# Moving the routed tiles into the middle of the graph steps of a two-layer adjacency and expert kernel

### Which function is being tuned?

```python
x = x + _L0_gnn_ref(_layernorm(x), adj, ...)   # softmax(q . (adj @ k)) * v, softmax over a graph's nodes
x = x + _L0_ffn_ref(_layernorm(x), ...)        # all 8 experts of 256x256, gated per node
x = x + _L1_gnn_ref(_layernorm(x), adj, ...)   # three layers: adj @ (x @ W) + b, relu after two of them
x = x + _L1_ffn_ref(_layernorm(x), ...)

def _L1_ffn_ref(x, expert_weights, expert_indices, w1, w2):   # w1 (8, 256, 1024), w2 (8, 1024, 256)
    x_flat = x.reshape(-1, 256)[:2048]         # in effect: T = 2048 routed tokens, two experts for each
    order = jnp.argsort(expert_indices.reshape(-1))
    xg = x_flat[order // 2]
    for e in range(8):
        h = gelu(xg @ w1[e]); y = where(bin == e, h @ w2[e], y)
    return zeros.at[order // 2].add(w * y)
```

### What does the change do?

- The 23 tiles run after the step of graph 21 (`BEFORE` = 22) instead of after graph 63. The steps of graphs 22 to 63 follow them.
- The gathers and sums of the 16 graphs (`COMBINE` = 26) are spread over steps 26 to 57, one graph in two steps: two gathers on GpSimd and two operations of 256 columns on VectorE.
- The tokens are scattered straight from the finished tile `xo` in steps 3 to 18, one graph a step, with no read back.
- Weights of the routed tiles have their own SBUF (`msplit`). To make room, values (128 KB a graph) and turned adjacency (64 KB a graph) are written to DRAM in the first stage and read back in each step; ScalarE's copy of the adjacency (`take_adj`) goes.

```diff
+    vd = nc.dram_tensor("values", [B, P, D], F32)
+    td = nc.dram_tensor("turned_adj", [B, P, P], F32)
...
+        v_st = [sb(f"v_st{i}", [P, D], F32, phase1) for i in range(4)]
+        adjT_st = [sb(f"adjT_st{i}", [P, P], F32, phase1) for i in range(4)]
...
+        vin = [sb(f"vin{i}", [P, D]) for i in range(2)]
...
-        v_all = sb("v_all", [P, B * D], F32, early)
-        adjT_all = sb("adjT_all", [P, B * P], F32, early)
...
+        msplit = sb("msplit", [P, 4 * KD * F], F32R, late)
...
+        BEFORE = TT + 6
+        COMBINE = BEFORE + 4
...
+            def stash(g):
+                sp.wait_ge(sem("adjT_kept"), g.n + 1)
+                sp.dma_start(td[bass.ds(g.n, 1)].rearrange("o p d -> (o p) d"), adjT_st[g.slot][:, :]).then_inc(
+                    sem(f"stashed{g.slot}"), 16)
+                sp.wait_ge(sem("v_kept"), g.n + 1)
+                sp.dma_start(vd[bass.ds(g.n, 1)].rearrange("o p d -> (o p) d"), v_st[g.slot][:, :]).then_inc(
+                    sem(f"stashed{g.slot}"), 16)
...
+            def load_and_stash(g):
+                load1(g)
+                if not isinstance(g.n, int) or g.n >= 3:
+                    stash(g.plus(-3))
...
             def load2(g):
                 wait_from(sp, sem("x1_ready"), g.n - 1)
+                sp.dma_start(vin[g.par][:, :], vd[bass.ds(g.n, 1)].rearrange("o p d -> (o p) d")).then_inc(
+                    sem(f"x_in{g.par}"), 16)
                 sp.dma_start(xin[g.par][:, :], x[bass.ds(g.n, 1)].rearrange("o p d -> (o p) d")).then_inc(
                     sem(f"x_in{g.par}"), 16)
+
+            def load_adj(g):
+                wait_from(sp, sem("agg2_done"), g.n - 1)
+                sp.dma_start(adjTs[g.par][:, :], td[bass.ds(g.n, 1)].rearrange("o p d -> (o p) d")).then_inc(
+                    sem(f"adjT_in{g.par}"), 16)
 
             def store(g):
                 sp.wait_ge(sem("x3_ready"), g.n + 1)
                 sp.dma_start(out[bass.ds(g.n, 1)].rearrange("o p d -> (o p) d"), xo[g.par][:, :]).then_inc(
...
+            def step(g, load=True):
+                if not isinstance(g.n, int) or g.n >= 3:
+                    store(g.plus(-3))
+                if load:
+                    load2(g.plus(4))
+                load_adj(g)
...
+            for n in range(2):
+                load2(Graph(n, 0, n))
+                load_adj(Graph(n, 0, n))
...
+            second_pair(step)
+            pairs_of_graphs(sp, step, 4, BEFORE - 4)
+            step(Graph(BEFORE - 4, BEFORE // 2 - 2, 0))
             sp.wait_ge(sem("scattered"), 16 * TOP * TT)
-            sp.wait_ge(sem("pv_ready"), B)
             load_rows(0)
-            store(Graph(B - 3, B // 2 - 2, 1))
+            step(Graph(BEFORE - 3, BEFORE // 2 - 2, 1))
             load_w1(1)
+            step(Graph(BEFORE - 2, BEFORE // 2 - 1, 0))
             load_rows(1)
-            store(Graph(B - 2, B // 2 - 1, 0))
...
             steps_of_tiles(sp, tile_step)
             store_tile(Graph(TILES - 2, (TILES - 2) // 2, (TILES - 2) % 2))
+            step(Graph(BEFORE, BEFORE // 2, 0))
             store_tile(Graph(TILES - 1, (TILES - 1) // 2, (TILES - 1) % 2))
-
...
+            def pair_and_sum(half):
+                t = half - COMBINE // 2
+                g = Graph(half * 2, half, 0)
+                load_x3(t)
+                step(g)
+                step(g.plus(1))
+                store_sum(t)
+
+            with sp.Fori(COMBINE // 2, COMBINE // 2 + TT) as half:
+                pair_and_sum(half)
+            pairs_of_graphs(sp, step, COMBINE + 2 * TT, B - 4)
...
+                if summed is not None:
+                    gather(summed)
                 if b2:
                     split_agg(2, g.plus(-2))
                 if nx2:
                     norm_rstd(pool, LNA, "c", g.n + 2)
...
-            def route(c):
-
-                own_wait(pool, (sem("scattered"), c * (16 * TOP)))
-                pool.dma_start(sx[:, :], out[bass.ds(c, 1)].rearrange("o p d -> (o p) d")).then_inc(
-                    sem("sx_in"), 16)
-                nc.gpsimd.tensor_copy(sidx[:, :], slot_i[:, bass.ds(c * TOP, TOP)]).then_inc(sem("sidx_ready"), 1)
-
-            def scatter(c):
-                own_wait(pool, (sem("sx_in"), (c + 1) * 16), (sem("sidx_ready"), c + 1))
+            def scatter(g):
+
+                own_wait(pool, (sem("scattered"), g.n * (16 * TOP)))
+                nc.gpsimd.tensor_copy(sidx[:, :], slot_i[:, bass.ds(g.n * TOP, TOP)]).then_inc(sem("sidx_ready"), 1)
+                own_wait(pool, (sem("x3_ready"), g.n + 1), (sem("sidx_ready"), g.n + 1))
                 for k in range(TOP):
                     nc.gpsimd.indirect_dma_start(
                         out=xg[:, :], out_offset=bass.IndirectOffsetOnAxis(ap=sidx[:, k:k + 1], axis=0),
-                        in_=sx[:, :], in_offset=None).then_inc(sem("scattered"), 16)
...
+                        in_=xo[g.par][:, :], in_offset=None).then_inc(sem("scattered"), 16)
+
+            def gather(t):
+
+                own_wait(pool, (sem("fy_in"), t * (16 * TOP)), (sem("f2"), t))
+                nc.gpsimd.tensor_copy(fslot[:, :], slot_i[:, bass.ds(t * TOP, TOP)]).then_inc(sem("gidx_ready"), 1)
+                own_wait(pool, (sem("gidx_ready"), t + 1))
+                for k in range(TOP):
+                    nc.gpsimd.indirect_dma_start(
+                        out=fy[k][:, :], out_offset=None, in_=yg[:, :],
+                        in_offset=bass.IndirectOffsetOnAxis(ap=fslot[:, k:k + 1], axis=0)).then_inc(sem("fy_in"), 16)
+
...
+            pairs_of_graphs(pool, step_and_scatter, 4, BEFORE - 4)
+            step_and_scatter(Graph(BEFORE - 4, BEFORE // 2 - 2, 0))
+            step(Graph(BEFORE - 3, BEFORE // 2 - 2, 1))
+            step(Graph(BEFORE - 2, BEFORE // 2 - 1, 0), rows=0)
+            step(Graph(BEFORE - 1, BEFORE // 2 - 1, 1))
             rstd_rows(1)
...
             steps_of_tiles(pool, tile_step)
...
+            pairs_of_graphs(pool, step, BEFORE, COMBINE)
...
+            def pair_and_sum(half):
+                g = Graph(half * 2, half, 0)
+                step(g, summed=half - COMBINE // 2)
+                step(g.plus(1))
...
-                nc.scalar.copy(adjT_all[:, bass.ds(g.n * P, P)], bank[2 + g.par][:, 0:P]).then_inc(
-                    sem("adjT_kept"), 1)
+                wait_from(act, sem(f"stashed{g.slot}"), g.quarter * 32)
+                nc.scalar.copy(adjT_st[g.slot][:, :], bank[2 + g.par][:, 0:P]).then_inc(sem("adjT_kept"), 1)
...
 
             def scale_v(g):
+                act.wait_ge(sem(f"x_in{g.par}"), (g.half + 1) * 32)
                 wait_from(act, sem("x1_ready"), g.n)
-                nc.scalar.activation(pv[:, :], v_all[:, bass.ds(g.n * D, D)], ACT.Copy,
+                nc.scalar.activation(pv[:, :], vin[g.par][:, :], ACT.Copy,
                                      scale=p_all[:, bass.ds(g.n, 1)]).then_inc(sem("pv_ready"), 1)
-
-            def take_adj(g):
-                wait_from(act, sem("agg2_done"), g.n - 1)
-                nc.scalar.copy(adjTs[g.par][:, :], adjT_all[:, bass.ds(g.n * P, P)]).then_inc(
-                    sem("adjTs_ready"), 1)
...
             steps_of_tiles(act, tile_step)
             split_w2(TILES - 1, last=True)
             keep_y(Graph(TILES - 2, (TILES - 2) // 2, (TILES - 2) % 2))
+            step(Graph(BEFORE, BEFORE // 2, 0))
             keep_y(Graph(TILES - 1, (TILES - 1) // 2, (TILES - 1) % 2))
+            step(Graph(BEFORE + 1, BEFORE // 2, 1))
+            pairs_of_graphs(act, step, BEFORE + 2, B - 2)
...
+            def add_first(t):
+                dve.wait_ge(sem("fx_in"), (t + 1) * 16)
+                dve.wait_ge(sem("fy_in"), (t + 1) * (16 * TOP))
+                wait_from(dve, sem("f2"), t)
+                nc.vector.scalar_tensor_tensor(out=facc[:, :], in0=fy[0][:, :], scalar=rw[:, bass.ds(t * TOP, 1)],
+                                               in1=fx[:, :], op0=ALU.mult, op1=ALU.add).then_inc(sem("f1"), 1)
+
+            def add_second(t):
+                dve.wait_ge(sem("f1"), t + 1)
+                wait_from(dve, sem("fo_out"), t * 16)
+                nc.vector.scalar_tensor_tensor(out=fo[:, :], in0=fy[1][:, :], scalar=rw[:, bass.ds(t * TOP + 1, 1)],
+                                               in1=facc[:, :], op0=ALU.mult, op1=ALU.add).then_inc(sem("f2"), 1)
...
-            def add(g):
-
-                dve.wait_ge(sem(f"fx_in{g.par}"), (g.half + 1) * 16)
-                for t in range(2):
-                    dve.wait_ge(sem(f"fy_in{g.par}_{t}"), 16 * TOP * (g.half + 1))
-                    wait_from(dve, sem("f2"), (g.n - 1) * 2)
-                    d = slice(t * D, (t + 1) * D)
-                    nc.vector.scalar_tensor_tensor(out=facc[g.par][:, d], in0=fy[g.par][t * TOP][:, :],
-                                                   scalar=rw[:, bass.ds((g.n * 2 + t) * TOP, 1)],
```

(215 more changed lines are left out.)

185 lines of the change are left out of this document (74 added, 111 removed).

### What did one profiled run look like?

The page is one execution under the profiler, slowest core; times in us unless marked ns, Lnnn a source line. Parts: engine busy times, 40 slices in busy tenths (PEclk is TensorE's granted clock), DMA queues, the critical chain, the costliest instruction groups (busy, mean ns, idle before and its releaser), DMA issues.

```text
span 1226.5 us, 28146 instructions
## 1 busy us (share of the span) xinstructions
PE 1110.4 (91%) x7123; PEld 980.8 (80%) x7123; DVE 910.3 (74%) x2584; ACT 583.4 (48%) x1634; POOL 637.1 (52%) x968
## 2 busy tenths in 40 slices
PE   3899996999999999999999999998689999999910
PEld 2667774888888888888888888887689999999910
DVE  6687775888888888888888888887367777777512
ACT  2666562444444444444444444444457676767600
POOL 3453332444444555555656554443357677777555
PEclk8999997999999999999999999999699999999965
DMA  6344420000000111111111110002256667666545
GB/s 162 112 124 143 125 78 17 20 26 26 26 26 26 43 38 47 42 45 44 44 43 47 40 45 26 26 26 94 71 182 199 225 198 220 204 221 207 169 121 161
DMA packets 103172, 114.63 MB, mean 93 GB/s; under 512 B 13068, under 2 KB 94440, under 8 KB 103144
## 3 DMA queue, kind: packets, MB, share of 16 engines
q1 hardware_dynamic: 99304, 103.81, 27.3%
q0 software_dynamic: 3840, 10.49, 2.8%
HBM read 87.53 MB, written 26.74 MB: 93 GB/s over the span
## 4 chain that ended last, share of the span: by engine, by line
PE 78%; DVE 7%; issue 6%; POOL 4%; DMA 2%; ACT 2%; POOLq 0%; DVEq 0%; SPq 0%; ACTq 0%
PE bank L88 21%; PE bank L89 20%; PE bank L90 20%; PE bank L1422 7%; DVE wsplit L1239 2%; PE bank L1337 2%; PE bank L1439 2%; DVE wsplit L1231 1%; PE bank L1323 1%; PE bank L1366 1%; POOL fy L671 1%; PE bank L1377 1%; DMA fy<-routed_y,fslot 1%; POOL rstd L329 1%; DVE stats L316 1%
## 5 line engine op out<-in xcount | busy, mean ns | idle before, releaser
L560 POOL TENSOR_TENSOR aT_lo<-aT,aT_hi 128x256 fp32r<-128x256 f32 x128 | 94.9, 741 | 253.3 <-ACT aT L787 252.9
L88 PE MATMUL bank<-wsplit,xT_lo 128*128 128x512 f32 x512 | 209.4, 409 | 0.0
L89 PE MATMUL bank<-wsplit,xT_hi 128*128 128x512 f32 x512 | 203.6, 398 | 0.0
L90 PE MATMUL bank<-wsplit,xT_hi 128*128 128x512 f32 x512 | 202.4, 395 | 0.0
L642 POOL TENSOR_TENSOR h_lo<-hf,h_hi 128x512 fp32r<-128x512 f32 x92 | 162.2, 1793 | 31.9 <-ACT hf L872 31.9
L782 ACT CAST aT_hi<-bank 128x256 fp32r<-128x256 f32 x192 | 71.6, 373 | 224.2 <-PE bank L1422 224.0
L1146 DVE SCALAR_TENSOR_TENSOR even<-bank,gw,even 128x256 f32<-128x256 f32 x320 | 153.4, 479 | 9.8 <-PE bank L90 3.2
L326 POOL TENSOR_SCALAR veps<-mv 128x1 f32<-128x1 f32 x151 | 34.0, 225 | 161.8 <-DVE mv L320 154.5
L90 PEld LDWEIGHTS bank<-wsplit,xT_hi 128*128 128x128 f32 x512 | 96.8, 189 | 23.6
L88 PE MATMUL bank<-gnn_hi,aT_lo 128*128 128x256 f32 x384 | 111.4, 290 | 2.1 <-POOL aT_lo L560 2.1
L88 PE MATMUL bank<-wsplit,h_lo 128*128 128x256 f32 x368 | 106.1, 288 | 6.1 <-DVE wsplit L1239 5.7
(11 more groups left out here) (193 smaller groups left out, 3225.5 us busy)
## 6 DMA issues: line engine op xcount, KB each, us to landing
wraw<-in_L_ffn_w_dram SPq DMA_DIRECT2D x46, 1024.0 KB, 5.6
xa<-in_x_dram SPq DMA_DIRECT2D x64, 128.0 KB, 2.1
xin<-in_x_dram SPq DMA_DIRECT2D x64, 128.0 KB, 2.0
out_dram<-xo SPq DMA_DIRECT2D x64, 128.0 KB, 1.7
routed_x<-zeros SPq DMA_DIRECT2D x46, 128.0 KB, 1.8
mx<-routed_x SPq DMA_DIRECT2D x23, 256.0 KB, 2.7
routed_y<-my SPq DMA_DIRECT2D x23, 256.0 KB, 5.8
adjin<-in_adj_dram SPq DMA_DIRECT2D x64, 64.0 KB, 1.8
```

The costliest lines, as they stand in the source:

```text
L88: pe.matmul(out, lhs_lo, rhs_hi, start=first, stop=False)
L89: pe.matmul(out, lhs_hi, rhs_lo, start=False, stop=False)
L90: return pe.matmul(out, lhs_hi, rhs_hi, start=False, stop=last)
L560: nc.gpsimd.tensor_tensor(aT_lo[l][:, :], aT[l][:, :], aT_hi[l][:, :].bitcast(F32), ALU.subtract).then_inc(sem(f"aT{l}_split"), 1)
```

### What were the times without the change?

| | before |
|---|---|
| time, median of 3 runs | 1229.06 us (1227.39 to 1231.11) |
| profiled execution: its own time | 1228.15 us |
| its span in the trace | 1226.5 us |
| TensorE busy | 1110.4 us (91%) |
| VectorE busy | 910.3 us (74%) |
| ScalarE busy | 583.4 us (48%) |
| GpSimd busy | 637.1 us (52%) |
| granted TensorE clock, mean | 0.955 |
| DMA | 114.63 MB, mean 93 GB/s |

### What was expected?

TensorE was taken to bound the graph steps, and gathers and sums in sequence the end. The terms 1229 - 56 - 7 + 4 + 4 gave 1174; predicted 1173 us, range 1159 to 1190.

### What happened to the run time?

Slower: a run takes 2.3% more time than it did.

The changed kernel takes 1256.71 us (median of 4 runs, 1255.1 to 1257.16) against 1228.22 us for the kernel before (now four runs, with one of 1226.9 us beside the three above). The ratio is 1.0226, 95% interval 1.0205 to 1.0248. The profiled span is 1254.5 us, 28.0 us longer than before.

What follows compares the result with a forecast made beforehand.

Steps and rivals of the forecast that it cites:

- The tail: Kernel end, gathers and sums one after another while TensorE idles: leaves the path, minus 56 us.
- the handover: Passage between graph steps and routed tiles: 38 us for 45, minus 7; leaving the tiles gains nothing.
- The last graph's layers: After the change they stand alone at the kernel's end: estimated 22 us with the last store.
- The first stage: 192 KB more per graph: DMA share from 0.43 to about 0.7, still fits; 4 us counted with later loads.
- the loads behind the stage: Loads after the first stage's end: add 3 us, within the 4 us counted.
- The prediction's own way to a slower kernel: First stage bound by issue queue and stores, 3.3 instead of 2.3 us a graph: about 1238 us; slower 0.03.
- The token sums: The 16 sums in graph steps: about 1 us of VectorE each, delaying TensorE 4 us in total.
- VectorE's idle sixth: In graph steps VectorE is busy 124.47 of 150.00 us, so work added there is cheap.
- -63 + 8: Summed terms: minus 56 tail and minus 7 handover; plus 4 token sums and 4 first stage with later loads.

### Why was the prediction wrong?

**Main cause.** The change wins about 60 us by running the routed tiles in the middle, but loses 44 us in the first stage and 41 us in the graph steps. Half of the loss in the stage comes from the order of one issue queue, and more than half of the loss in the steps from a small copy of indices on GpSimd. With both put right the same change takes 1206.34 us, 0.9843 of the kernel before (0.9819 to 0.9866), instead of 1256.71 us, 1.0226 of it. The granted clock was 1.00 in the stage and in the graph steps on both sides and has no part in it.

**The tail and the handover: right.** The forecast took 56 us for the idle tail of gathers and sums and 7 us for entering and leaving the tiles. The marks in the two traces give 59.5 us less for everything outside the first stage and the graph steps. The last graph's layers alone took 20.4 us, for 22 estimated; the other parts were only measured together.

**The first stage: the step that failed.** The prediction went from the DMA share, 0.43 for 131 GB/s, to "about 0.7 and still fit", and counted 4 us with the loads behind the stage. The share did fit: it rose to 0.52 in the slowed stage, and to 0.58 where the order was put right. But the store of a graph's values stands in one queue ahead of later graphs' loads, and waits there for ScalarE's copy. A graph cost about 3.2 us instead of 2.4 while slots were zeroed, and the stage 44.2 us more (225.7 us for 181.5). Issuing the store one graph later, with the same transfers, ended the stage at 202.5 us, 23.2 us sooner. Halving the number of zeroing transfers, with the same bytes, gave 6.7 us of the kernel's time more, so the number of issues is a second cause. The last 12.5 us of the stage are open: in that run the queue still starts one issue after the other, 0.585 us apart on average, but no run took more of them away. The prediction's own way to a slower kernel, a stage held by its issue queue at 3.3 us a graph and 64 us more, was the right kind of event, with too small a chance. It counted 20 us more for the stage than was measured, and its 1238 us were still 19 us too few, since it put almost nothing on the steps.

**The scatter steps: a term that was missing.** These are the 16 steps in which GpSimd scatters a graph's tokens with two indirect transfers. The sum had nothing for them, on the ground that what is added to a step that TensorE fills is cheap; TensorE had been busy for 150.00 of 150.00 us in steps with scatters. Before, the copy of the two indices stood in another step than the transfers; in the change it stands right in front of them, in every one of 16 steps, with 0.81 us of waiting behind a copy of 0.18 us. That pushes the split of an aggregate past the moment at which TensorE needs it. Graph 0 to 21 took 17.8 us more. With the copies one step earlier 12.0 of these came back (230.63 to 218.66 us); the other 5.8 us are open.

**The token sums: mis-sized.** The forecast was 4 us, on the ground that VectorE was idle for a sixth of the time. Measured: 23.4 us for graphs 23 to 63. The index copy of the gathers is 13.0 of them (433.5 to 420.5 us). That leaves 10.4 us for 15.3 us of additions on VectorE. With the additions cut to 8 of their 256 columns, 8.2 us less work, the stretch became 8.1 us shorter. So the part that was cut had been passed on almost in full. All 15.3 us cannot have been, since only 10.4 us are left; but VectorE's idle sixth took up a third of them at most, and the forecast had it take up three quarters (4 us of about 16 passed on). Where that idle time lies, VectorE's waits in the kernel before show (from 443 to 852 us, 40 steps; what waited for whom, total us, times, longest):

```profile
DVE gthr L1115 <- ACT gtanh L761: 12.4, 39, 0.6
DVE even L1146 <- PE bank L90: 11.7, 20, 1.8
DVE xn L336 <- POOL rstdb L329: 9.5, 21, 0.6
DVE gpart L1099 <- PE bank L1380: 7.8, 39, 0.6
```

They are short waits of a chain with the other engines (gate, experts' sum, normalisation). That an operation put behind such a wait lengthens the chain is the reading that fits; only the cut of the additions was measured. TensorE's busy share understates the result: its 512-column matmuls are drawn 0.40 us long while they start 0.23 us apart (at 499.71, 499.94 and 500.17 us in the kernel before), so a gap begins to count as idle only 0.17 us late. From 801 to 1234 us of the kernel after it is drawn idle for 14.3 us, where the steps grew by 23.4. Before the change no such gaps were there (from 700 to 721 us no two starts lie over 0.44 us apart; after it, from 900 to 922 us, the two widest are 0.85 and 1.08 us): TensorE was full there, and what the forecast lacked was how late each side result may come.

**In sum.** The forecast of 1173 us had -63 + 8; the spans differ by -59.5 + 44.2 + 2.1 + 17.8 + 23.4, which is 28.0.

### What carries over to other kernels?

When transfers are added to a queue, list what each of them waits for, and put a wait on fresh work behind all loads that later work needs; a share of bandwidth says nothing of that. In a step that one engine fills, look at the distance between each side engine's result and the moment it is needed, not at the side engine's idle share. Small handshakes (a copy of two columns and the wait for it) belong in the step before.

### What did the runs show of the hardware?

One queue starts plain transfers of 64 and 128 KB about 0.55 us apart where nothing holds it, though each issue is drawn 0.33 to 0.38 us long (121.28, 121.83, 122.37, 122.91, 123.46, 123.99 us in the run with the store one graph later). Five issues a graph are therefore about 2.75 us, more than the 2.3 to 2.4 us that a graph took in the first stage before. On GpSimd a copy of 128x2 values is 0.18 us, but the wait for its own semaphore and the start of the indirect transfer took 0.81 us more; with the wait long fulfilled 0.17 us passed. VectorE's multiply-add takes 0.48 us for 256 columns and still 0.22 us for 8.
